# A two-layer transformer kernel: its opening rewritten, short reciprocals in layer 1, and operands read where they lie

## What was changed

The opening does layer norm and values for batch 0 only, in another order, from loads in another order and in smaller parts; each of batch 0's eight normalised tiles has its own place, and `hT` is written by ScalarE directly. Batch 1's layer norm and values become side steps of groups 0 and 1, and seven of the eight gates side steps of group 2 (one stays ahead of group 0). PSUM copies of the modulation and of the joined weights go from VectorE to ScalarE. Layer 1's reciprocal is taken of 4 columns and then spread by a copy. The values and layer 1's query weights are read by TensorE in `vbig`, `V1` and `Wq1`; GpSimd's copies of them are left out. The feed-forward gate goes from GpSimd to VectorE, and the key ropes are done earlier in their group. Layer 1's RMS scaling is cut into four side steps a batch.

```diff
+FIRST = ([("stats", 2, 0), ("first", 2, 0), ("turn", 2, 0), ("turn", 2, 1), ("val", 2, 0), ("val", 2, 1), ("turn", 2, 2),
+          ("val", 2, 2), ("val", 2, 3), ("turn", 2, 3), ("val", 2, 4)],
+         [("val", 2, 5), ("val", 2, 6), ("val", 2, 7), ("wq1", 2, 0)],
+         [("gate", n, b) for n, b in ((0, 1), (1, 0), (1, 1), (2, 0), (2, 1), (3, 0), (3, 1))], [])
 def side_of(n):
-    return SIDES[n % G] if G <= n < 3 * G else []
+    return FIRST[n] if n < G else SIDES[n % G] if n < 3 * G else []
...
 # SyncE
-            sp.dma_start(wmod[:, 0], a["wmod"][:, 0]).then_inc(s_wm, 16)
-            sp.dma_start(X[:], xv).then_inc(s_x, 16)
+            sp.dma_start(wmod[:, 0, :, 0:512], a["wmod"][:, 0, :, 0:512]).then_inc(s_wm, 16)
+            sp.dma_start(X[:, 0:TT, :], xv[:, 0:TT, :]).then_inc(s_x, 16)
+            sp.dma_start(ident[:], a["ident"]).then_inc(s_id, 16)
+            sp.dma_start(WQ, a["wq"][0]).then_inc(s["wq"], 16)
+            for k in range(KT):
+                sp.dma_start(Wv[k], a["wv"][:, k, :]).then_inc(s_wv, 16)
...
 # TensorE
+            def prepare_later():
+                pe.wait_ge(s_wm2, 32)
+                pe.wait_ge(LNS["A"]["used"], TT)
+                modulation(0, (1,), OTp)
+                modulation_rows(0)
+                modulation_rows(1)
+                pe.wait_ge(s["pc"], NPROJ[0] + AHEAD)
+                modulation(1, (0, 1), mis)
+                modulation_rows(2)
+                modulation_rows(3)
+                pe.wait_ge(s_w1, 80)
+                joined_weights()
...
-                        last = mm(o, WQ[0:QR, 0, m, :], qcT[:, cols], start=True, stop=True)
+                        last = mm(o, Wq1[:, g * HG + m, :], qcT[:, cols], start=True, stop=True)
...
+                    if kind == "val":
+                        t = b * TT + p
+                        pe.wait_ge(s_nh, p // 2 + 1)
+                        for k in range(KT):
+                            last = mm(mis[:, :], hT[:, k, t * P:(t + 1) * P], Wv[k], start=(k == 0), stop=(k == KT - 1))
...
-                                last_ = mm(OTp[:, :], Vs[:, j, :], PT[0][c % 2], start=(j == 0), stop=(j == i))
+                                last_ = mm(OTp[:, :], vbig[:, b * TT + j, n % G * D:(n % G + 1) * D], PT[0][c % 2], start=(j == 0), stop=(j == i))
...
-                pe.wait_ge(s["wq"], 16)
-                np_ = NPROJ[0]
+                np_ = NPROJ[0]
+                for t in range(TT // 2):
+                    turn_first(t)
+                pe.wait_ge(s["wq"], 16)
+                pe.wait_ge(s_mTc, 1)
+                pe.wait_ge(LNS["A"]["hT"], TT // 2)
                 for c, m in enumerate(HEADS[0]):
-                    project(0, 0, 0, m, c, START_BANKS[c % 2], 1)
+                    project(0, 0, 0, 0, m, c, START_BANKS[c % 2], 1)
+                pe.wait_ge(s_wv, 32)
+                for t in range(TT // 2):
+                    values_first(t)
+                for t in range(TT // 2, TT):
+                    turn_first(t)
+                for t in range(TT // 2, TT):
+                    values_first(t)
                 for c in range(AHEAD):
-                    project(0, 0, 1, HEADS[0][c], np_ + c, START_BANKS[(np_ + c) % 2], 1)
-                pe.wait_ge(s["pc"], np_ + AHEAD)
+                    project(0, 0, 0, 1, HEADS[0][c], np_ + c, START_BANKS[(np_ + c) % 2], 1)
+                prepare_later()
                 pe.wait_ge(s["qk"], np_)
...
-            modulation(0)
-            modulation_rows(0)
-            modulation_rows(1)
-            layer_norm_products("A", Wv, 512)
...
+            modulation(0, (0,), mis)
             attention()
...
 # VectorE
-                                    ve.reciprocal(rinvw[:, :].rearrange("p (h d) -> p h d", h=HG),
-                                                  rsum[:, i % 2, :].unsqueeze(2).to_broadcast([P, HG, KVR])).then_inc(s["rinv"], 1)
+                                    link(ve.reciprocal(rinv[:, i % 2, :], rsum[:, i % 2, :]))
+                                    ve.tensor_copy(rinvw[:, :].rearrange("p (h d) -> p h d", h=HG),
+                                                   rinv[:, i % 2, :].unsqueeze(2).to_broadcast([P, HG, KVR])).then_inc(s["rinv"], 1)
...
 # GpSimd, group(n)
-                        gp.tensor_copy(Vs, vbig[:, b * TT:(b + 1) * TT, g * D:(g + 1) * D]).then_inc(s["vs"], 1)
                         pool.wait_ge(s_wo, n * 16 + 16)
-                    else:
-                        pool.wait_ge(s_qk1, (b + 1) * TT)
-                        gp.tensor_copy(Vs[:, :, 0:KVR], V1[:, b * TT:(b + 1) * TT, :]).then_inc(s["vs"], 1)
...
-                            gp.tensor_copy(WQ[0:QR, 0, 0:HG, :], Wq1[:, g2 * HG:(g2 + 1) * HG, :]).then_inc(s["wqs"], 1)
```

More of the change, by code:

```diff
@@ L221, in program @@
         xn = Rs[:, :].rearrange("p (u m) -> p u m", u=2)
-        hTs = PTs[:, 0, :].rearrange("p (u k q) -> p u k q", u=2, k=KT)
+        start_rows = [region[:, u * M:(u + 1) * M] for region in (PTs[:, 0, :], PTs[:, 1, :], Rs, OTs) for u in range(2)]
         Pr = big[:, 0:8192].rearrange("p (u h k) -> p u h k", u=2, h=HG)
         QT = big[:, 8192:12288].rearrange("p (h t) -> p h t", h=HG)
-        rope_v = Pr[:, 0, 0:2, :].rearrange("p u (w t) -> p u w t", w=2)
         K0 = big[:, 12288:12800], rtv[:, 3072:3584]
@@ L415, in _, with modulation @@
             mm, tr = nc.tensor.matmul, nc.tensor.transpose
-            def modulation(l):
-                for c in range(12):
+            def modulation(l, parts, bank):
+                for c in [6 * part + c for part in parts for c in range(4)]:
                     for k in range(KT):
-                        last = mm(mis[:, 2 * c:2 * c + 2], wmod[:, l, k, c * P:(c + 1) * P], sc[:, k, 2 * l:2 * l + 2],
+                        last = mm(bank[:, 2 * c:2 * c + 2], wmod[:, l, k, c * P:(c + 1) * P], sc[:, k, 2 * l:2 * l + 2],
                                   start=(k == 0), stop=(k == KT - 1))
@@ L455, in turn_h, with turn_first @@
                 last.then_inc(s["turned"], 1)
[L457 to L460, removed]
-                for k in range(KT):
[L462 to L474, removed]
+            def turn_first(t):
+                la = LNS["A"]
+                pe.wait_ge(la["xn"], t + 1)
+                if t >= 2:
+                    pe.wait_ge(la["hT"], t - 1)
+                for k in range(KT):
+                    last = tr(ptp[t % 2][:, k * P:(k + 1) * P], start_rows[t][:, k * P:(k + 1) * P], ident[:])
+                last.then_inc(la["turned"], 1)
@@ new lines, in values_first @@
+            def values_first(t):
+                la = LNS["A"]
+                if t >= 2:
+                    pe.wait_ge(la["used"], t - 1)
+                pe.wait_ge(la["hT"], t + 1)
+                for k in range(KT):
+                    last = mm(VALUE_BANKS[t % 2], hT[:, k, t * P:(t + 1) * P], Wv[k], start=(k == 0), stop=(k == KT - 1))
+                last.then_inc(la["mm"], 1)
+            def prepare_later():
[10 more added lines that the diff above has]
+                joined_weights()
+                pe.wait_ge(s_mTc, 4)
+                pe.wait_ge(s_mbc, 4)
+                pe.wait_ge(s_cwc, 3)
@@ L476, in attention, with project @@
             def attention():
-                def project(L, b, half, m, done, o=mis[:, :], open_=0):
+                def project(L, b, g, half, m, done, o=mis[:, :], open_=0):
                     if not isinstance(done, int) or done > open_:
@@ L504, in side @@
                 def side(kind, ph, p, b):
-                    q = (b * 2 + ph) * (TT // 2) + p
+                    q = pair_index(ph, p, b)
                     t = b * TT + 2 * p
-                    if kind == "turn":
+                    if kind == "val":
+                        t = b * TT + p
+                        pe.wait_ge(s_nh, p // 2 + 1)
+                        for k in range(KT):
+                            last = mm(mis[:, :], hT[:, k, t * P:(t + 1) * P], Wv[k], start=(k == 0), stop=(k == KT - 1))
+                        last.then_inc(s_am, 1)
+                    elif kind == "turn":
                         pe.wait_ge(s_nx, q + 1)
@@ L582, in group @@
                         elif kind == "A":
-                            if c == 0:
-                                pe.wait_ge(s["vs"], n + 1)
+                            if c == 0 and n == 0:
+                                pe.wait_ge(LNS["A"]["used"], TT)
+                            if c == 0 and n == G:
+                                pe.wait_ge(s_au, TT)
+                            if c == 0 and n in (2 * G, 3 * G):
+                                pe.wait_ge(s_qk1, (b + 1) * TT)
                             if c % 2 == 0:
@@ L631, in _ @@
             pe.wait_ge(s_wm, 32)
-            modulation(0)
-            modulation_rows(0)
-            modulation_rows(1)
-            pe.wait_ge(s_c, 16 * 6)
-            pe.wait_ge(s_mbc, 2)
-            pe.wait_ge(s_mTc, 1)
-            layer_norm_products("A", Wv, 512)
```

(157 more changed lines are left out.)

164 lines of the change are left out of this document (65 added, 99 removed).

## The computation

```
x: (2, 1024, 256) f32; two layers, each: modulation, attention, modulation, feed-forward
mod = silu(c) @ wmod                      # sa, ca, ga, sb, cb, gb; gates ga, gb kept at |g| >= 0.25
# layer 0
h = layernorm(x) * (1 + ca) + sa
q, k, v = h @ w_aq, h @ w_ak, h @ w_av    # 4 groups x 4 heads, one k and v of 128 per group; rope on q, k
x = x + ga * (causal_softmax(q k^T) v) @ w_ao
h = layernorm(x) * (1 + cb) + sb
x = x + gb * hyperbolic(h @ W * scale)
# layer 1
h = layernorm(x) * (1 + ca) + sa
qc  = rms_norm(h @ wq_down)   (96);  kvc = rms_norm(h @ wkv_down)   (64)
q   = [qc @ wq_up, rope(qc @ wq_rope)]; k, v from kvc; rope(h @ wk_rope)      # 16 heads
x = x + ga * causal_softmax(q k^T / sqrt(192)) v @ wo
h = layernorm(x) * (1 + cb) + sb
x = x + gb * (routed experts, top 6 of 64, + shared experts)(h)
```

## The kernel as it stood

| what | us |
|---|---|
| median of 3 runs | 2194.05 |
| the profiled execution | 2195.81, span 2193.9 |
| busy over the span | PE 2005.1, DVE 1091.9, ACT 912.2, POOL 990.6 |
| PE busy in 0 to 120 us | 95.2, granted clock 0.66 in 60 to 80, 0.74 in 100 to 120, else 1.00 |
| PE busy in 1100 to 1900 us | 720.9; DVE 473.4, ACT 376.7, POOL 333.3 |
| chain of waits, shares of the span | PE 74%, DVE 12%, POOL 5%, issue 4%, ACT 3%, DMA 2% |
| layer 1's wide reciprocal, L1108, 128x256 | 64 of 1.75, from 1070.9 to 1845.1 |
| GpSimd's copy to `Vs` in layer 0, L1380 | 8 of 1.04 |

### Profiler output for the unedited kernel

One profiled execution on the slowest core, in us unless ns is written; L12 is line 12 of the kernel. 1 busy time (PEld: TensorE's weight loads), 2 busy tenths in 40 slices (PEclk: granted clock), 3 DMA queues, 4 the chain that ended last, 5 costly groups with the idle time before them and its releaser, 6 DMA issues.

```text
span 2193.9 us, 27338 instructions
## 1 busy us (share of the span) xinstructions
PE 2005.1 (91%) x9530; PEld 1265.0 (58%) x9530; DVE 1091.9 (50%) x2514; ACT 912.2 (42%) x2160; POOL 990.6 (45%) x821
## 2 busy tenths in 40 slices
PE   7899999999999999999998898899999998779994
PEld 5555555555565555556555454555555554668883
DVE  4533433334343534434555655456565565854445
ACT  2133433433444444444444444344454444423331
POOL 1144445453625434463435343434545340667772
PEclk9899999999999999999999999999999999999997
DMA  6200000000000000000000000000000000349886
GB/s 235 94 22 0 22 1 22 1 22 0 22 1 1 22 1 22 0 20 1 4 1 1 0 1 1 1 1 1 1 1 1 1 15 1 121 131 243 230 240 158
DMA packets 50499, 91.21 MB, mean 42 GB/s; under 512 B 9920, under 2 KB 36544, under 8 KB 49728
## 3 DMA queue, kind: packets, MB, share of 16 engines
q1 hardware_dynamic: 38080, 72.72, 10.0%
q0 software_dynamic: 12288, 16.79, 4.2%
HBM read 72.32 MB, written 17.17 MB: 41 GB/s over the span
## 4 chain that ended last, share of the span: by engine, by line
PE 74%; DVE 12%; POOL 5%; issue 4%; ACT 3%; DMA 2%; DVEq 0%; SPq 0%; POOLq 0%
PE sco L501 20%; PE ps L591 11%; PE ps L580 10%; PE ps L614 6%; PE ps L485 6%; PE ps L595 5%; PE sco L720 3%; PE ps L487 2%; PE sco L738 2%; DVE rtv L1013 1%; PE ps L603 1%; DVE rinvw L1108 1%; DMA routed_sum<-big,kcs 1%; PE ps L462 1%; DVE Ss L1013 1%
## 5 line engine op out<-in xcount | busy, mean ns | idle before, releaser
L1340 POOL TENSOR_TENSOR rtv<-big,att 128x512 f32<-128x512 f32 (+1 forms) x135 | 171.5, 1271 | 800.4 <-ACT big L796 750.3
L580 PEld LDWEIGHTS ps<-ident,big 128*128 128x128 f32 x2304 | 276.3, 142 | 200.6 <-issue 142.0
L580 PE MATMUL ps<-ident,big 128*128 128x128 f32 x2304 | 331.2, 277 | 28.7 <-DVE att L1112 10.7
L790 ACT ACTIVATE big<-rtv,nmax 128x128 f32<-128x128 f32 (+7 forms) x256 | 198.0, 774 | 325.8 <-DVE nmax L1013 325.6
L1112 DVE COPY PTs<-ps 128x512 f32<-128x512 f32 x216 | 147.6, 683 | 353.7 <-PE ps L580 353.3
L591 PE MATMUL ps<-PTs,att 128*128 128x512 f32 x576 | 296.6, 597 | 8.1 <-DVE PTs L1112 4.7
L501 PE MATMUL sco<-hT,big 128*128 128x512 f32 (+3 forms) x768 | 298.8, 508 | 0.4 <-DVE nmax L1013 0.2
L790 ACT ACTIVATE big<-Ss,nmax 128x128 f32<-128x128 f32 (+7 forms) x256 | 197.9, 773 | 185.3 <-DVE nmax L1013 184.4
L1013 DVE CUSTOM_DVE_ANT_0 rtv<-sco,rtv 128x128 f32<-128x128 f32 (+7 forms) x256 | 192.9, 754 | 99.9 <-PE sco L501 99.1
L1013 DVE CUSTOM_DVE_ANT_0 Ss<-sco,rtv 128x128 f32<-128x128 f32 (+7 forms) x256 | 191.5, 748 | 69.6 <-PE sco L501 62.2
L614 PE MATMUL ps<-att,OTs 128*128 128x256 f32 x768 | 190.4, 384 | 13.6 <-DVE OTs L1117 11.9
(11 more groups left out here) (215 smaller groups left out, 2853.1 us busy)
## 6 DMA issues: line engine op xcount, KB each, us to landing
att<-in_we SPq DMA_DIRECT2D x64, 496.0 KB, 3.9
att<-in_wq SPq DMA_DIRECT2D x8, 640.0 KB, 4.0
routed_sum<-rinvw SPq DMA_DIRECT2D x2, 2176.0 KB, 12.6
att<-in_wo SPq DMA_DIRECT2D x8, 512.0 KB, 4.9
vbig<-routed_sum SPq DMA_DIRECT2D x8, 512.0 KB, 6.6
big<-in_wmod SPq DMA_DIRECT2D x2, 1536.0 KB, 9.1
att<-in_we SPq DMA_DIRECT2D x64, 48.0 KB, 4.6
X<-in_x SPq DMA_DIRECT2D x1, 2048.0 KB, 12.5
```

The source lines that it names most:

```text
L580: last_ = tr(ptp[c % 2][:, h * P:(h + 1) * P], Pr[:, i % 2, h, j * P:(j + 1) * P], ident[:])
L790: af(Pr[:, i % 2, j, 0:(i + 1) * P], Ss[c % 2][:, 0:(i + 1) * P], ACT.Exp, scale=-1.0, bias=nmax[:, c % 2:c % 2 + 1], accum_out=rsum[:, i ...
L1340: gp.tensor_tensor(r[lo:P, 0, :], q[lo:P], rope[lo:P, 0, w], ALU.mult).then_inc(s["ropem"], 1)
```

## Forecast, written ahead of the run

Bounds: TensorE waiting in the opening, then TensorE nearly always busy in layer 0, with VectorE sharing the chain in layer 1. Gains of 30 (opening), 13 (reciprocal) and 2 us (copies), together 45, gave 2149 us, range 2118 to 2174.

## Timing with the edit

Run time went down by 2.3%.

The changed kernel takes 2144.67 us (median of 4, 2143.91 to 2145.32) against 2194.78 us (4 runs): ratio 0.9773, 95% interval 0.9756 to 0.9790, 50 us less. The profiled execution has a span of 2142.5 us, 51.4 us less.

The account below looks back on a forecast made before the run.

Parts of the forecast that it names:

- The opening gives about 30 us: Opening: first value product of group 0 comes 49 us earlier, less 19 us charged for values moved out, about 30 us gained.
- The charge for the half of the values: Groups 0 and 1: moved value products, 16 transposes and waits for the one shared PSUM bank cost 19 us.
- sixteen products of 0.594 us, 9.5 us: Groups 0 and 1, where TensorE is the limit: the moved value products alone cost 9.5 us of the 19 charged.
- I take half, 13 us: Layer 1: the wide reciprocal holds 31 us of the chain; replacing it by a short one and a copy gains 13 us.
- under a third: Layer 1 on VectorE: short reciprocal plus copy should take under a third of the wide reciprocal's 1.75 us.
- other waits close in: Layer 1: other waits close in behind the shortened reciprocal, so only half is taken as gain, 13 us.
- GpSimd's dropped copies lie mostly off the path: 2 us: GpSimd: the copies left out were mostly not on the path, so dropping them gains only 2 us.
- The feared end: Side steps and their single bank stall groups 0 to 2, layer 1 gains nothing: about 2205 us; slower by over 0.2%: 0.04.

## Afterwards

### Why the total came near and its parts did not

The kernel became 50 us faster; 45 us were forecast. The main cause is the short reciprocal in layer 1 (groups 8 to 15 of the 16 attention groups, counted from 0). With the reciprocal of 256 columns put back alone, the changed kernel took 2173.52 us instead of 2144.67, 27 us more by the ratios to the kernel before; given to the kernel before alone, the short one took off 21 us. The forecast had named the opening as the main part, 30 us, with 13 us for the reciprocal and 2 us for GpSimd's copies. All three missed: the opening gave 12.1 us, the reciprocal 20 to 25 and the copies 5.5. That the sum came near is luck, as these errors, and a gain of 5.5 us in layer 1 that had no term, cancel.

**"The opening gives about 30 us" failed.** It gave 12.1: 36.1 us to group 0's first addition, less 24.0 us by which groups 0 to 2 grew. Three terms were wrong.
- The forecast had group 0's first value product 49 us earlier, at 66 us. It came at 80.39 instead of 115.21, 34.8 us earlier. The idle time that was to go (the load of all of X, the roping ahead of the first value product) did go. But batch 0's values ended at 44.7 us, not 34, and the joined weights were copied at 72.5, not 60. A value tile or a projection costs TensorE 1.72 us in the chain of waits. Five projections and eight value tiles stand between the start of the first projection (17.76 us; forecast 16) and the last value: 22.4 us at this price, where the forecast had 18.
- The charge for the half of the values that was moved into groups 0 and 1 was 19 us, and those groups grew by 14.2 and 5.2 us, so that sum held, but by luck. Its first term did not hold: "sixteen products of 0.594 us, 9.5 us". The list of groups gives a mean for each record, and a product in f32 is two records that overlap; the chain shows 0.86 us. With half of these products left out the two groups lost 4.3 and 2.6 us, 0.86 us for each of eight; all sixteen are 13.8 us. The other 5.6 us of the growth are transposes and waits, for which the charge had 9.5 us.
- Nothing was charged for group 2, which got 4.6 us longer with no more work for TensorE. Seven gates on VectorE were put there, and two of them delay one copy that TensorE waits for, by 2.9 us; then TensorE's clock is nearly all at the lower of its two levels, 1.2 instead of 2.4 GHz (granted clock 0.52 in the next 3 us). Without the gates the group took 116.9 us, as before.

The price of a value tile, two products in four records, stood in the chain of the kernel before too (start us, us, what):

```profile
30.30 1.72 PE ps L462 x4
```

The Trainium skill, page "FP8 and Floating Point Precision", section "TensorE Precision Notes", has a true f32 product go through the array four times. The trace agrees, if one column enters at each clock: 4 times 512 columns at 2.4 GHz are 0.853 us, an estimate, and the chain shows 0.86 us.

**"I take half, 13 us" for the reciprocal failed in size.** The mechanism held: VectorE took its instructions one behind another, and the wide reciprocal (64 of 1.75 us) stood between a maximum and a copy that TensorE waited for. The new pair, 0.17 and 0.60 us, is under half of the old one and not "under a third". The forecast started from the 31 us (3.7% of 840 us) that the chain gives the reciprocal by name, and took half of what would come free because "other waits close in". Its 13 us fit no working shown: half of 31 us is 15.5, and half of the two thirds that a pair of one third frees is 10.3. The pair of 0.77 us frees 56% of the 31 us, 17 us by an estimate from these numbers, and more than all of that came out: 20 us in layer 1 with the short reciprocal alone (786.6 to 766.8 us), and 25.5 went back in when it was undone. The clock was not behind it, being 0.99 in layer 1 both with the wide reciprocal put back and without. The name held only a part of what the instruction cost. At the place looked at, 0.72 us stood under its name and 0.86 us behind it under "issue", while it was still running. "Issue" was 6.3% of the chain in layer 1 before, 3.2% after, and 6.3% again with the wide reciprocal back.

**"GpSimd's dropped copies lie mostly off the path: 2 us" was low.** With the copies put back the kernel took 2156.16 us; of the 8.6 us by the ratios, layer 1 shows 5.5, and the rest of the growth is as large where only the wide reciprocal was put back. The copies are small (0.6 us each in layer 1), but the value copy is the last link ahead of a group's first value product. In the kernel before, three such waits held TensorE for 9.9 us.

**The rest.** With the wide reciprocal and GpSimd's copies both put back, 2176.49 us, the loss in layer 1 is 30.2 us, near the sum of 25.5 and 5.5, so the two add. Layer 1 is then still 5.5 us shorter than before, a part for which the forecast had no term (10.4 us where both kernels compared have the short reciprocal and the copies). The gate moved to VectorE, the key ropes done earlier in their group and the finer RMS scaling remain as causes; none was tried alone, so that share stays open. The feared end, "about 2205 us" with 1 us lost in each of 100 steps of groups 0 to 2, does not add up (100 us lost and 49 gained make 2245 us), and it did not come: these groups grew by 24.0 us in all, of which 13.8 are products, and GpSimd's ropes, which were to end last, have no share left in the chain.

### What to carry to other kernels

On an engine that works through its instructions one behind another, as VectorE does here, price an instruction by what stands behind it, and count the "issue" that follows it in the chain, not only the share under its own name; of the 62 us that VectorE saved in layer 1 (111.9 us of wide reciprocals, less 11.1 of short ones and 38.4 of copies), 20 to 25 us came out of the time, though VectorE had been busy for only 59% of that stage (462.85 of 786.6 us). Take the cost of a matmul from the spacing of its records in the chain, after comparing the count of records with the count in the program. Work moved into a stage where TensorE is the limit came back in full here (13.8 us of products), and work put on another engine there came back too where it landed ahead of a copy that TensorE needed (4.6 us for the gates).

### What the runs showed of the hardware

A wait of 2.9 us of TensorE was followed by about 3 us at half of its clock, and the group became 4.6 us longer. In layer 1's groups 9 to 11, where waits are frequent, the granted clock was 0.95 before and 0.98 after, and TensorE was busy 9.3 us less with as many records, so part of the 24.0 us gained there is clock. Busy time of the engines in these groups, before:

```profile
1174.90:1499.90 325.00, 283.62 (x1409) 167.69 (x1408) 184.74 (x389) 147.64 (x349) 138.12 (x116) 0.95 0.00 1
```

and after:

```profile
1159.60:1460.60 301.00, 274.30 (x1409) 162.21 (x1409) 167.98 (x417) 147.11 (x349) 130.13 (x108) 0.98 0.00 1
```

The clock also falls in one execution and not in another where TensorE's program is the same. In the opening of the changed kernel it was 0.88 from 44.7 to 72.5 us, with group 0's first addition at 85.5 us:

```profile
44.70:72.50 27.80, 25.57 (x153) 20.32 (x151) 4.75 (x7) 7.69 (x14) 11.94 (x11) 0.88 0.18 57
```

With the wide reciprocal and the copies back, neither of which changes TensorE's program up to group 0's first value product, it was 1.00, and the addition came at 82.1 us:

```profile
44.70:72.00 27.30, 24.22 (x163) 19.20 (x162) 6.59 (x15) 10.45 (x21) 13.98 (x13) 1.00 0.29 94
```

A difference of 3 us between two single profiles is therefore not yet an effect. The groups' own lengths are the better measure, but not a sure one: groups 3, 4 and 7 are equal to the tenth in all these kernels, while group 5 took 125.2 us in the changed kernel at a clock of 1.00 and 128.1 us, at 0.97, in the one with only the wide reciprocal back, which is the same up to there. GpSimd's rope step takes 1.27 us whether it works on 128, 64 or 32 partitions, so four of them, 5.1 us, are the same for a layer-1 projection that ropes 64 partitions as for a layer-0 one that ropes 128. Groups of GpSimd before, 100 to 1900 us:

```profile
L1340 POOL TENSOR_TENSOR rtv<-big,att 128x512 f32<-128x512 f32 x71 | 90.2, 1271 | 370.7 <-ACT big L796 322.9 <-DVEq L1135 46.4
L1340 POOL TENSOR_TENSOR rtv<-big,att 64x512 f32<-64x512 f32 x64 | 81.3, 1271 | 429.8 <-ACT big L796 427.4
L1344 POOL TENSOR_TENSOR rtv<-big,att 32x512 f32<-32x512 f32 x64 | 81.2, 1269 | 5.0
```
